# Third norm of the last three chunks on VectorE instead of GpSimd, in the drain of a decoder layer's query phase

## The diff under test

The third norm of chunks 5, 6 and 7 is computed by VectorE. GpSimd still computes their `rstd`, and returns before the rest. In VectorE's drain `first_residual(last)` is split into its sum and its statistics, and the norm of chunk 5 stands between the two; the norm of chunk 6 stands between `second_residual(last - 1)` and `softmax_dif(last)`; the norm of chunk 7 stands between `second_residual(last)` and `hid(0, 3)`. The orders of TensorE and ScalarE are as before.

```diff
+NV = 3
...
                 mv, rs = lnbuf[2][1], lnbuf[2][3]
                 rstd(e, 2)
+                if e >= CH - NV:
+                    return
                 pool.wait_ge(ln[2][3], e + 1)
                 wait(pool, t3_ps, 2 * e)
                 wait(pool, xn3_save, 16 * e)
...
-            def first_residual(d):
+            def first_sum(d):
                 dve.wait_ge(bo_in, d + 1)
                 residual(d, pT, wo_ps, x1)
+
+            def first_stats(d):
                 dve.wait_ge(x1, 2 * d + 2)
                 apart(dve)
                 stats(d, 1)
+
+            def first_residual(d):
+                first_sum(d)
+                first_stats(d)
+
+            def third_norm(e):
+
+                dve.wait_ge(t3_ps, 2 * e)
+                dve.wait_ge(xn3_save, 16 * e)
+                normalize(e, 2, lambda j: XN3C[:, j, :])
...
             last = CH - 1
             second_residual(last - 2)
-            first_residual(last)
+            first_sum(last)
+            third_norm(last - 2)
+            first_stats(last)
             softmax_dif(last - 1)
             softmax_prob(last - 1)
             normalize(last, 1, lambda j: XN[:, j, :])
...
             second_residual(last - 1)
+            third_norm(last - 1)
             softmax_dif(last)
             softmax_prob(last)
             logits(last - 1, pF[1])
             hid(0, 2)
             second_residual(last)
+            third_norm(last)
             hid(0, 3)
             hid(0, 4)
```

## What the kernel has to compute

```python
def _layernorm(x, axis=-1, eps=1e-05):
    m = jnp.mean(x, axis=axis, keepdims=True)
    v = jnp.var(x, axis=axis, keepdims=True)
    return (x - m) / jnp.sqrt(v + eps)

x = x + _L0_attn_ref(_layernorm(x, axis=-1), ...)      # first norm
x = x + _L0_xattn_ref(_layernorm(x, axis=-1), ...)     # second norm
x = x + _L0_ffn_ref(_layernorm(x, axis=-1), ...)       # third norm: router, experts, shared expert
```

## Where the time went without the edit

| | before |
|---|---|
| device time, median of 3 (lowest to highest) | 725.94 us (725.75 to 726.66) |
| the profiled execution: its time | 728.25 us |
| the profiled execution: its span | 726.5 us |
| PE busy | 669.6 us (92%) |
| DVE busy | 420.3 us (58%) |
| ACT busy | 295.2 us (41%) |
| POOL busy | 245.2 us (34%) |
| chain that ended last, PE's share | 84% |
| `ARENA` written by POOL at L488 (`XN3C`), x32 | 39.4 us, 1243 ns each |

### Profiler output for the unedited kernel

The page is one execution under the profiler, slowest core; times in us unless marked ns, Lnnn a source line. Parts: engine busy times, 40 slices in busy tenths (PEclk is TensorE's granted clock), DMA queues, the critical chain, the costliest instruction groups (busy, mean ns, idle before and its releaser), DMA issues.

```text
span 726.5 us, 16412 instructions
## 1 busy us (share of the span) xinstructions
PE 669.6 (92%) x5918; PEld 527.0 (73%) x5919; DVE 420.3 (58%) x1084; ACT 295.2 (41%) x625; POOL 245.2 (34%) x261
## 2 busy tenths in 40 slices
PE   4899999986799999997979999999999999999994
PEld 2688888872457677775666555788888888888884
DVE  3555555424567667784422875454455655654898
ACT  1144444445456555541232411224345555555321
POOL 3011233100104422344123007777425665665000
PEclk9999999997799999998989999999999999999997
DMA  7952111100001011110011007822225554553952
GB/s 259 327 238 92 58 48 48 48 4 1 1 0 58 14 49 59 59 59 28 31 59 58 1 0 245 307 103 102 89 67 160 160 160 151 166 162 109 403 190 102
DMA packets 43855, 77.61 MB, mean 107 GB/s; under 512 B 7648, under 2 KB 32032, under 8 KB 42784
## 3 DMA queue, kind: packets, MB, share of 16 engines
q1 hardware_dynamic: 35920, 57.69, 23.0%
q0 software_dynamic: 6912, 18.95, 7.3%
q10 hardware_dynamic: 976, 0.33, 0.2%
HBM read 34.86 MB, written 33.70 MB: 94 GB/s over the span
## 4 chain that ended last, share of the span: by engine, by line
PE 84%; DVE 7%; POOL 2%; issue 2%; ACT 2%; DMA 1%; DVEq 0%; SPq 0%; POOLq 0%; ACTq 0%
PE pO L754 26%; PE pK L754 22%; PE pF L754 19%; PE pT L754 10%; PE pT L1197 3%; PE pT L942 2%; POOL ARENA L488 2%; DVE X L1690 2%; PE pT L774 1%; ACT ARENA L590 1%; DMA ARENA<-in_xwvT 1%; DVE ln_st L1248 1%; DVE ARENA L1365 1%; DVE ARENA L1362 1%; DVE ARENA L1371 1%
## 5 line engine op out<-in xcount | busy, mean ns | idle before, releaser
L521 POOL DMA_INDIRECT rows_y<-XN,DEST x80 | 80.7, 1009 | 71.2 <-DVE DEST L1666 65.0
L437 POOL TENSOR_SCALAR ln_ve<-ln_mv 128x4 f32<-128x4 f32 x24 | 5.6, 231 | 258.1 <-DVE ln_mv L1252 257.0
L754 PE MATMUL pK<-XN 128*128 128x128 f32 x640 | 85.2, 276 | 1.5 <-DVE XN L1652 1.5
L515 POOL DMA_INDIRECT slots_x<-XN,SLOT x64 | 64.5, 1007 | 63.5 <-DVE SLOT L1593 44.3
L754 PE MATMUL pO<-SPLIT 128*128 128x256 f32 (+2 forms) x456 | 74.4, 311 | 5.6 <-DVE SPLIT L1497 3.9
L754 PEld LDWEIGHTS pK<-XN 128*128 128x128 f32 x640 | 77.8, 192 | 2.1 <-DVE XN L1652 1.7
L754 PE MATMUL pT<-SPLIT 128*128 128x256 f32 (+1 forms) x480 | 75.6, 311 | 0.0
L754 PEld LDWEIGHTS pT<-SPLIT 128*128 128x128 f32 x480 | 66.1, 194 | 11.0 <-issue 6.1
L754 PEld LDWEIGHTS pO<-SPLIT 128*128 128x128 f32 (+1 forms) x456 | 64.7, 192 | 12.7 <-DVE SPLIT L1497 4.5
L658 ACT ACTIVATE WQO<-pK 128x512 f32<-128x512 f32 (+1 forms) x48 | 28.4, 595 | 62.4 <-PE pK L754 62.3
L754 PE MATMUL pO<-ARENA,XN 128*128 x160 | 47.9, 381 | 0.3 <-DVE XN L1657 0.3
(11 more groups left out here) (222 smaller groups left out, 1385.3 us busy)
## 6 DMA issues: line engine op xcount, KB each, us to landing
slots_x<-ARENA SPq DMA_DIRECT2D x12, 860.0 KB, 5.7
XN<-slots_x SPq DMA_DIRECT2D x80, 129.0 KB, 2.1
X<-in_x SPq DMA_DIRECT2D x8, 512.0 KB, 5.7
XN<-ARENA SPq DMA_DIRECT2D x8, 512.0 KB, 3.3
XT<-ARENA SPq DMA_DIRECT2D x8, 512.0 KB, 3.1
ARENA<-in_wgu SPq DMA_DIRECT2D x2, 2048.0 KB, 16.4
XN<-rows_y SPq DMA_DIRECT2D x4, 1024.0 KB, 8.3
ARENA<-rows_y SPq DMA_DIRECT2D x4, 1024.0 KB, 16.8
```

What stands on the lines that cost most here:

```text
L515: pool.indirect_dma_start(slots_x, bass.IndirectOffsetOnAxis(ap=SLOT[:, j, t:t + 1], axis=0), XN3T[:, t, :], None).then_inc(sc, 16)
L521: pool.indirect_dma_start(rows_y, bass.IndirectOffsetOnAxis(ap=DEST[:, s % 8:s % 8 + 1], axis=0), YE[:, s % 4, :], None).then_inc(ye_out[s ...
L754: return pe.matmul(out_, lhsT, rhs, start=start, stop=stop, **kw)
```

## Expected

TensorE, 92% busy, was taken to set the time. From 725.9 us, 8.7 us of idling and 3.5 us of clock were subtracted, giving about 713.8 us, 8 times in 10 between 710.8 and 718.5 us.

## On the chip

The edit saved 1.7% of the run time.

The changed kernel takes 715.31 us (711.95 to 715.99, 5 executions), the kernel before beside it 726.66 us (725.75 to 728.11, 5 executions). The ratio is 0.9829, with a 95% interval of 0.9807 to 0.9851. By it the changed kernel is 12.4 us faster, between 10.8 and 14.0; the two medians are 11.35 us apart.

The account below looks back on a forecast made before the run.

Parts of the forecast that it names:

- GpSimd's norm was on the path: Drain: TensorE waits only for GpSimd's third norm, idling 5.20, 4.96 and 0.90 us before the transposes of chunks 5, 6, 7.
- 8.7 us less idling: Drain: with the norm on VectorE, TensorE idles 3.9 us less at chunks 5 and 6 each, at most 0.9 at 7.
- 3.5 us of clock: Transposes and query_out behind the gaps of chunks 5 and 6 run faster, some 3.5 us, if 1.2 us gaps keep the clock.
- Nothing given back on VectorE: Drain: VectorE waits for rstd and does 1.4 us more per chunk before the softmax, yet probabilities are ready in time.
- The strongest way to end slower: VectorE's rstd waits and later work hold TensorE at second norm, prob_t and down matmuls: 2 us net loss, 728 us; slower 0.02.
- The gain reaches the end: Behind the drain: TensorE hardly idles there, so the drain's gain should reach the end of the kernel.
- the start of the sum: Whole kernel: the time before the change, 725.9 us, from which the forecast gains were subtracted.

## Review

### Why the prediction was right

The time before was 726.66 us and the time after 715.31 us, where 713.8 us was forecast, with 710.8 to 718.5 us as its range. The cause is that TensorE, which bounds the kernel, no longer stands idle for GpSimd's third norm in the drain. The norm takes VectorE 1.38 us per chunk instead of 5.15 us on GpSimd, and the drain, from the start of chunk 6's `scores` to the start of `gate_up(0, 5)`, fell from 57.84 to 45.04 us: 8.91 us by less idling and 3.89 us by the clock that the idling had cost.

- **GpSimd's norm was on the path.** The forecast took TensorE's waits of 5.20, 4.96 and 0.90 us for GpSimd's norm of chunks 5, 6 and 7 as time of the kernel. Moving chunk 5's norm alone to VectorE made the kernel 1.01% faster (721.36 against 728.67 us), chunk 6's alone 0.75% (723.12 us). In the drain they brought 6.80 and 5.04 us; the sum leaves 0.96 us of the 12.80 for chunk 7.
- **8.7 us less idling.** Measured: 8.91 us, of which chunk 5 brought 3.88 and chunk 6 4.13 (3.9 each were forecast), and chunk 7 0.90. The gaps were foreseen at 1.3 us for chunks 5 and 6 and came out at 1.32 and 0.83 us; chunk 7's vanished.
- **3.5 us of clock.** Measured: 3.89 us of busy time for the same matmuls, the granted clock of the drain up from 0.88 to 1.00. Behind the gaps of chunks 5 and 6 the eight transposes took 1.97 us each time and the eight `query_out` matmuls 3.19 and 2.60 us; in the changed kernel it is 1.09 and 1.89 us. The cause was tested by itself: the old kernel with 64 useless transposes in its gaps kept the gaps' length and the full clock, and was 3.4 us faster by the ratio (medians 725.10 and 728.67 us), its drain 3.69 us shorter. The forecast made this term depend on an assumption, that gaps of about 1.2 us (its own sum leaves 1.3) keep the clock up. Here it held, with gaps of 1.32 and 0.83 us in one profile and 1.33 and 0.83 in another; that such a gap never costs clock is not shown, for a wait of 1.50 us elsewhere did so in one of eight profiles. The Trainium skill, "TensorE: Matmul & The Clock Gate", Part 1, says that TensorE drops from 2.4 to 1.2 GHz when idle. The traces agree for the long gaps: clock 0.50 and eight transposes in 1.97 us behind a gap of 5.20 us, 1.09 us where the gap was filled.
- **Nothing given back on VectorE.** It now waits 1.69 us for rstd at chunks 6 and 7, but the softmax probabilities were ready in time: for chunk 6 they ended at 340.07 us, and TensorE came to them at 341.34 us, without a gap. The strongest way to end slower asked VectorE's waits and later work to hold TensorE at the second norm, the probabilities or the down matmuls. No such gap came: the 2.15 us of idling left in the drain are the two gaps of 1.32 and 0.83 us.
- **The gain reaches the end.** From `gate_up(0, 5)` on, the kernel takes 333.2 us in the profile after (710.2 - 376.98) and 333.7 us in that before (726.5 - 392.78), so nothing of the drain's gain is lost there.

The size of the time was a little off. The forecast gain of 12.2 us is close to the drain's 12.80 and to the 12.4 us (10.8 to 14.0) of the ratio, yet the forecast time is 1.5 us under the median. About 0.7 us of that is the start of the sum, 725.9 us from three executions, where the five beside the changed kernel had a median of 726.66. The other 0.8 us lie within the interval: the medians are 11.35 us apart, the ratio says 12.4. The terms of the sum as written give 713.7 us, not 713.8, which changes nothing.

The forecast put no price on the order of VectorE; it only placed chunk 5's norm ahead of the statistics of chunk 7. With the norm behind them, the drain was 3.15 us longer, 1.47 us by idling and 1.68 us because the clock fell behind a gap of 2.79 us. When 20 useless transposes filled that gap the drain lost only the 1.47 us. The time of the whole kernel didn't show the difference between the two: 718.19 us without the filling, 718.33 us with it, on another chip.

### What to carry to other kernels

Look in the drain of a pipeline for the engine whose slow step stood hidden in the steady state: there it is bare, and a busier but faster engine may have room. Price a gap of TensorE twice, once by its length and once by the matmuls behind it that run at the low clock, if it falls; an experiment that fills the gap with useless matmuls measures the second part alone. When two profiles are compared, measure the changed stage between two fixed instructions, for the difference of the spans holds the clock's luck elsewhere (here 3.0 of 16.3 us).

### What the runs showed of the hardware

- The same wait doesn't always cost clock. Behind a wait of 2.17 us at the turn to the query phase, two matmuls took 1.22 us in the profile before and 0.70 in the one after; in eight profiles the clock was low behind this wait seven times. Behind a wait of 1.50 us at the start of the expert loop, eight matmuls took 1.16 us in seven of the eight profiles and 1.80 us in one, that of the kernel with chunk 5's norm behind the statistics and its gap filled. The Trainium skill, "TensorE: Matmul & The Clock Gate", Part 1, has the clock's check free-running, not tied to the kernel's start. The profiles agree so far as the same code met it differently; the check itself is in none of them. Nine executions of the changed kernel took 711.95 to 716.62 us; the shortest had a mean granted clock of 0.988, the others 0.980 to 0.982.
- The clock can fall after the gap is over: with the gap of 2.79 us TensorE was back at work at 339.94 us, the clock was still 1.00 until 340 and 0.50 from 341 us on, and 1.68 us were lost. In the gap of 5.20 us of the kernel before it fell while TensorE still stood idle: 1.00 until 339 us, 0.50 from 340 us on, with the next matmul at 342.05 us.
- GpSimd needed 5.15 us for four scale-and-shift operations on 128x256 floats that took VectorE 1.38 us, 3.7 times as long. The Trainium skill, "GPSIMD Engine Reference", 4.1, has elementwise operations of one input on GpSimd at roughly line rate. For this operation, one tensor with a mean and a factor per row, the trace doesn't agree, and the measurement decides.
